# Weights that land where their low halves will lie, with their splitting spread over the first bodies

## The diff under test

Each weight is laid out on the host so that a partition's row is contiguous, and is loaded whole into the memory that its low half will take. SyncE issues the mask, the identity, x and context first and then all fourteen weights and the tables, with no waits between them; the three MLP weights follow after the second group's loads. ScalarE makes the high half straight from the landed weight (with the scale, or from int32), and VectorE or GpSimd overwrites the landed weight with the low half. These steps stand inside bodies -1 and 0, and TensorE waits for each weight at its first use. The selection table comes as bf16 from the host. In the norms of GpSimd only the second of two operations signals.

```diff
-        W = {n: (sb(f"{n}_hi", [P, NC, D], F32R), sb(f"{n}_lo", [P, NC, D], F32R)) for n in names}
+        for n in names + ["d_gate", "d_up", "d_down"]:
+            rows_, cols_ = (NHC, D) if n == "d_down" else (NC, HID) if n[0] == "d" else (NC, D)
+            with nc.sbuf_tensor(f"{n}_landed", [P, rows_ * cols_], I32 if n[0] == "d" else F32) as x:
+                landed_in[n] = x
+            lo = sb(f"{n}_lo", [P, rows_, cols_], F32R)
+            W[n] = (sb(f"{n}_hi", [P, rows_, cols_], F32R), lo)
...
 # SyncE
+            sp.dma_start(CD.t1[0:SEQ, 0:P].bitcast(I32), io["mask"].rearrange("b i j k -> b (i j k)")).then_inc(maskset_in, 16)
+            table(ident[:], "ident", ident_in)
+            load_x(0)
+            load_ctx(0)
+            weight("a_k")
+            weight("a_q")
+            table(rope[:], "rope", rope_in)
+            table(cols[:], "cols", cols_in)
+            weight("a_q_rot")
+            weight("a_k_rot")
+            weight("a_v")
+            weight("c_k")
+            table(decay[:], "decay", decay_in)
+            weight("a_gate")
+            sp.dma_start(bias[:], io["bias"].partition_broadcast(P)).then_inc(bias_in, 16)
...
+            weight("c_out")
             sp.wait_ge(dve_const, NDVE_CONST)
+            mask(0)
+            load_ctx(1)
+            load_x(1)
+            for n in D_NAMES:
+                weight(n)
+            mask(1)
...
 # TensorE, in each function that uses a weight first
+            def weights(u, *ns):
+                if not later(u):
+                    for n in ns:
+                        pe.wait_ge(w_at[n], LOW)
...
 # ScalarE
+            def weight_high(n):
+                act.wait_ge(w_at[n], LANDED)
+                if n == "a_v":
+                    act.wait_ge(w_centred, 3)
+                act.activation(flat(W[n][0]), landed(n), ACT.Copy, scale=SCALES.get(n, 1.0)).then_inc(w_at[n], 1)
...
 # VectorE, body
                     low(n, "ctx_T", "a_c_hi", flat(c_lo), flat(c_hi))
+                if beginning(k, -1):
+                    weight_low("a_k")
+                    weight_centred()
...
                     low(n, "x_T", "a_x_hi", flat(AB.x_lo), flat(AB.x_hi))
+                if beginning(k, -1):
+                    weight_low("a_q_rot")
+                    weight_low("a_k_rot")
+                    weight_low("a_v")
...
                     a_rotate(n, 2)
+                if beginning(k, 0):
+                    weight_low("d_gate")
...
+                if beginning(k, 0):
+                    weight_low("d_up")
                 if n is not None:
                     a_decay(n, 0, 0)
...
                     a_decay(n, 1, 0)
+                if beginning(k, 0):
+                    weight_low("d_down")
+                if n is not None:
                     a_decay(n, 1, 2)
...
 # GpSimd, norm
-                    pool.tensor_scalar(dst[:, s * D:(s + 1) * D], x[:, s, :], nm.negmean[:, s:s + 1], nm.rstd[:, s:s + 1],
-                                       ALU.add, ALU.mult).then_inc(S[n + "_xhat"].sem, 1)
+                    ins = pool.tensor_scalar(dst[:, s * D:(s + 1) * D], x[:, s, :], nm.negmean[:, s:s + 1], nm.rstd[:, s:s + 1],
+                                             ALU.add, ALU.mult)
+                ins.then_inc(S[n + "_xhat"].sem, 1)
```

More of the change, by code:

```diff
@@ L81, in group, with beginning @@
     return it if lives(it) else None
+def beginning(k, first):
+    return isinstance(k, int) and k == first
 FIRST, LOOP, REST = -1, 2, NG + (-1)
@@ L154, in build @@
                  "b_r", "b_k", "b_v", "c_q", "c_k", "c_v", "c_out"]
-        W = {n: (sb(f"{n}_hi", [P, NC, D], F32R), sb(f"{n}_lo", [P, NC, D], F32R)) for n in names}
-        W["d_gate"] = (sb("d_gate_hi", [P, NC, HID], F32R), sb("d_gate_lo", [P, NC, HID], F32R))
-        W["d_up"] = (sb("d_up_hi", [P, NC, HID], F32R), sb("d_up_lo", [P, NC, HID], F32R))
-        W["d_down"] = (sb("d_down_hi", [P, NHC, D], F32R), sb("d_down_lo", [P, NHC, D], F32R))
+        landed_in, W = {}, {}
+        for n in names + ["d_gate", "d_up", "d_down"]:
[4 more added lines that the diff above has]
+            W[n] = (sb(f"{n}_hi", [P, rows_, cols_], F32R), lo)
         decay = sb("decay", [P, H, P])
@@ L245, in build @@
         S = signals(
-            x_in=16, ctx_in=16, a_stats=2, a_aggr=2, a_small=2, a_rstd=1, a_xhat=2, a_x_hi=1, a_c_hi=1,
+            x_in=16, ctx_in=16, a_stats=2, a_aggr=2, a_small=2, a_rstd=1, a_xhat=1, a_x_hi=1, a_c_hi=1,
             a_th=1, a_sg=1, a_xb=1, a_qk=2, a_qv_hi=2, a_qv_lo=2, a_k_hi=1, a_k_lo=1,
@@ L250, in build @@
             a_grstd=NEWTON + 1, a_gsq=NEWTON, a_gprod=NEWTON, a_gsum=NEWTON, a_yg=1, a_y_hi=1,
-            b_stats=2, b_aggr=2, b_small=2, b_rstd=1, b_xhat=2, b_d=1, b_xr=2, b_xk=2,
+            b_stats=2, b_aggr=2, b_small=2, b_rstd=1, b_xhat=1, b_d=1, b_xr=2, b_xk=2,
             b_xr_hi=1, b_xr_lo=1, b_xk_hi=1, b_xk_lo=1, b_relu=1, b_k2_hi=1, b_k2_lo=1, b_x2=1,
-            mask_in=16, c_mask=1, c_kcols=1, c_stats=2, c_aggr=2, c_small=2, c_rstd=1, c_xhat=2, c_x_hi=1,
+            mask_in=16, c_mask=1, c_kcols=1, c_stats=2, c_aggr=2, c_small=2, c_rstd=1, c_xhat=1, c_x_hi=1,
             c_k_hi=1, c_k_lo=1, c_kv=2, c_q_hi=NC, c_q_lo=1, c_qv_hi=2, c_qv_lo=2, c_xb=1,
             c_part0=NC, c_part1=NC, c_rz=2, c_y_hi=1,
-            d_stats=2, d_aggr=2, d_small=2, d_rstd=1, d_xhat=2, d_x_hi=1,
+            d_stats=2, d_aggr=2, d_small=2, d_rstd=1, d_xhat=1, d_x_hi=1,
             d_th=NHC, d_a=NHC, d_h_hi=NHC, d_h_lo=NHC, d_down=NHC - 1, out_done=16,
         )
-        load = sem("load")
         decay_in = sem("decay_in")
[L264 to L268, removed]
+        w_at = {n: sem(f"{n}_at") for n in W}
+        LANDED = 16
+        HIGH, LOW = LANDED + 1, LANDED + 2
+        w_centred = sem("w_centred")
+        cols_in, rope_in, ident_in, bias_in, sel_in = sem("cols_in"), sem("rope_in"), sem("ident_in"), sem("bias_in"), sem("sel_in")
+        maskset_in = sem("maskset_in")
         mask_prep, mask_T, dve_const, act_const = sem("mask_prep"), sem("mask_T"), sem("dve_const"), sem("act_const")
         v_zero = sem("v_zero")
-        NLOAD, NDVE_CONST, NACT_CONST = 7, 10, 3
+        NDVE_CONST, NACT_CONST = 8, 3
         def flat(x):
@@ L288, in apart, with landed @@
             eng.sem_inc(stepped, 1)
-        stage = [AB.qk[:, 0], AB.qk[:, 1], CD.qk[:, 0], CD.qk[:, 1]]
-        wf = [flat(CD.p)[:, 512 * k:512 * k + 512] for k in range(4)]
-        SLOTS = len(stage)
         SCALES = {"a_out": 0.5, "b_v": 0.5, "c_q": 0.25}
[L295 to L312, removed]
+        D_NAMES = ["d_gate", "d_up", "d_down"]
+        centred = flat(CD.xb)
+        def landed(n):
+            return centred if n == "a_v" else landed_in[n][:]
         block = ctx.enter_context(nc.Block())
@@ L321, in _, with weight, table @@
         def _(sp):
[L322 to L326, removed]
+            def weight(n):
+                sp.dma_start(landed_in[n][:], io[n]).then_inc(w_at[n], LANDED)
+            def table(dst, n, landed):
+                sp.dma_start(dst, io[n]).then_inc(landed, 16)
             def load_x(u):
@@ L346, in store @@
                 sp.dma_start(io["out"][seqs(j)].rearrange("s p c -> p s c"), CD.xb[:]).then_inc(S["out_done"].sem, 16)
[L348 to L354, removed]
             def body(k):
@@ L366, in body @@
                     mask(n)
[L368 to L378, removed]
-            sp.wait_ge(dve_const, NDVE_CONST)
[L380 to L383, removed]
+            sp.dma_start(CD.t1[0:SEQ, 0:P].bitcast(I32), io["mask"].rearrange("b i j k -> b (i j k)")).then_inc(maskset_in, 16)
[13 more added lines that the diff above has]
+            sp.dma_start(bias[:], io["bias"].partition_broadcast(P)).then_inc(bias_in, 16)
+            weight("a_out")
+            weight("c_v")
+            weight("b_k")
+            weight("b_r")
+            weight("b_v")
+            weight("c_q")
+            table(flat(sel).bitcast(I32), "sel", sel_in)
+            weight("c_out")
+            sp.wait_ge(dve_const, NDVE_CONST)
+            mask(0)
[4 more added lines that the diff above has]
+            mask(1)
             for k in range(1, LOOP):
@@ L491, in a_v @@
             def a_v(u):
+                weights(u, "a_v")
                 bank = r.bank("v")
@@ L502, in a_gate @@
             def a_gate(u):
+                weights(u, "a_gate")
                 bank = r.bank("gate")
@@ L513, in a_q @@
             def a_q(u):
+                weights(u, "a_q")
                 bank = r.bank("q")
@@ L524, in a_q_rot @@
             def a_q_rot(u):
+                weights(u, "a_q_rot")
                 bank = r.bank("q_rot")
@@ L535, in a_k @@
             def a_k(u):
+                weights(u, "a_k")
                 bank = r.bank("k")
@@ L546, in a_k_rot @@
             def a_k_rot(u):
+                weights(u, "a_k_rot")
                 bank = r.bank("k_rot")
@@ L609, in a_out @@
             def a_out(u):
```

(174 more changed lines are left out.)

4 lines of the change are left out of this document (removed).

## What the kernel has to compute

```python
x = x + retention(layernorm(x), ctx, ctx, W_Q, W_K, W_V, g_w, g_b, out_w, out_b)  # 16 heads, rotary, decay mask, gate
x = x + channel_mix(layernorm(x), W_r, W_k, W_v, mu_r, mu_k)     # sigmoid(r) * (relu(k)**2 @ W_v.T)
x = x + cross_attention(layernorm(x), ctx, ctx, mask, Wq, bq, Wk, bk, Wv, bv, Wo, bo)  # 16 heads, softmax
x = x + gated_mlp(layernorm(x), w_gate, w_up, w_down)            # hidden 768, int32 weights * (1/127)
```

## Baseline

| what | value |
|---|---|
| median of 3 runs | 1707.54 us (1707.48 to 1708.52) |
| profiled execution, its own time | 1709.15 us |
| its span in the trace | 1707.3 us |
| TensorE matmuls busy | 1580.4 us (93%) |
| VectorE busy | 1366.3 us (80%) |
| ScalarE busy | 969.6 us (57%) |
| GpSimd busy | 965.0 us (57%) |
| HBM read, written | 25.47 MB, 8.39 MB |

### Profiler output for the unedited kernel

The page is one execution under the profiler, slowest core; times in us unless marked ns, Lnnn a source line. Parts: engine busy times, 40 slices in busy tenths (PEclk is TensorE's granted clock), DMA queues, the critical chain, the costliest instruction groups (busy, mean ns, idle before and its releaser), DMA issues.

```text
span 1707.3 us, 53088 instructions
## 1 busy us (share of the span) xinstructions
PE 1580.4 (93%) x18690; PEld 1469.6 (86%) x18690; DVE 1366.3 (80%) x2703; ACT 969.6 (57%) x1819; POOL 965.0 (57%) x1652
## 2 busy tenths in 40 slices
PE   0579999999999999999999999999999999999986
PEld 0468999999999999999999999999999999999975
DVE  5377888888888888888888888888888888888852
ACT  3145665655556565565665555566655556656542
POOL 4345655565566556555655655565565556556542
PEclk9789999999999999999999999999999999999997
DMA  6000000000000000000000000000000000000000
GB/s 213 13 14 8 21 19 19 12 13 19 12 19 19 19 13 12 19 14 17 19 19 18 6 19 19 12 19 19 19 6 19 19 12 19 19 19 6 7 7 14
DMA packets 33743, 34.26 MB, mean 20 GB/s; under 512 B 2289, under 2 KB 33201, under 8 KB 33585
## 3 DMA queue, kind: packets, MB, share of 16 engines
q1 hardware_dynamic: 33712, 33.86, 6.4%
HBM read 25.47 MB, written 8.39 MB: 20 GB/s over the span
## 4 chain that ended last, share of the span: by engine, by line
PE 75%; POOL 12%; ACT 5%; issue 4%; DVE 2%; DMA 1%; SPq 0%; ACTq 0%; POOLq 0%; DVEq 0%
PE bank L405 22%; PE bank L412 10%; PE bank L438 6%; PE bank L421 6%; PE bank L842 6%; PE bank L587 4%; PE bank L781 4%; POOL ab_k_lo L1754 3%; PE bank L428 3%; PE bank L850 3%; PE bank L452 3%; POOL ab_y L1768 2%; POOL cd_t L1695 2%; PE bank L473 2%; ACT ab_qv_hi L1028 2%
## 5 line engine op out<-in xcount | busy, mean ns | idle before, releaser
L1749 POOL TENSOR_TENSOR h_lo<-cd_t,h_hi 128x256 fp32r<-128x256 f32 x192 | 144.3, 765 | 268.3 <-ACT h_hi L1154 265.0
L1139 ACT ACTIVATE cd_p<-bank,kcols 128x512 f32<-128x512 f32 x256 | 188.2, 777 | 46.9 <-PE bank L763 46.9
L1368 DVE TENSOR_TENSOR ab_p<-bank,decay 128x512 f32<-128x512 f32 x256 | 161.5, 683 | 37.9 <-PE bank L587 35.9
L1439 DVE TENSOR_REDUCE mx<-bank 128x4 f32<-128x512 f32 x256 | 159.1, 684 | 35.9 <-PE bank L721 35.9
L1147 ACT ACTIVATE cd_t<-bank 128x256 f32<-128x256 f32 x192 | 73.1, 382 | 87.7 <-PE bank L412 84.1
L1707 POOL TENSOR_TENSOR cd_xb<-x,bias 128x512 f32<-128x512 f32 x32 | 41.8, 1307 | 130.4 <-DMA out_x<-cd_xb 130.4
L842 PE MATMUL bank<-d_down_hi,h_hi 128*128 128x256 f32 x384 | 114.0, 319 | 0.6 <-ACT h_hi L1154 0.6
L405 PE MATMUL bank<-cd_x_hi,d_gate_hi 128*128 128x256 f32 x384 | 107.0, 299 | 2.3 <-ACT cd_x_hi L1016 1.6
L1715 POOL TENSOR_TENSOR ab_p<-cd_p 128x512 f32<-128x512 f32 x64 | 83.0, 1297 | 34.2 <-DVE cd_p L1339 34.2
L405 PE MATMUL bank<-cd_x_hi,d_gate_lo 128*128 128x256 f32 x384 | 101.2, 285 | 0.0
L405 PE MATMUL bank<-cd_x_hi,d_up_lo 128*128 128x256 f32 x384 | 101.2, 285 | 0.0
(11 more groups left out here) (300 smaller groups left out, 5926.2 us busy)
## 6 DMA issues: line engine op xcount, KB each, us to landing
cin<-in_ctx SPq DMA_DIRECT2D x32, 256.0 KB, 2.7
xin<-in_x SPq DMA_DIRECT2D x32, 256.0 KB, 2.7
out_x<-cd_xb SPq DMA_DIRECT2D x32, 256.0 KB, 2.2
decay<-in_decay SPq DMA_DIRECT2D x1, 1024.0 KB, 7.8
bias<-in_bias SPq DMA_DIRECT2D x1, 512.0 KB, 4.6
ab_p<-in_sel SPq DMA_DIRECT2D x1, 512.0 KB, 5.7
cd_p<-in_d_gate SPq DMA_DIRECT2D x2, 256.0 KB, 2.9
cd_t<-in_d_up SPq DMA_DIRECT2D x2, 256.0 KB, 5.0
```

The lines of the kernel that those rows point to most:

```text
L1139: act.activation(flat(CD.p[:, g]), bank[:], ACT.Exp, bias=kcols[:, s, 1:2], scale=kcols[:, s, 0:1]).then_inc(r.drained(f"c_score{4 * s + g ...
L1368: dve.tensor_tensor(AB.p[:, g].rearrange("k c a q -> k c (a q)"), bank[:].rearrange("k (c n) -> k c n", c=NC), decay[:].rearrange("k (c h) ...
L1439: dve.tensor_reduce(mx[:].rearrange("q (c g) s a -> q g s c a", g=4)[:, g, s], bank[:].rearrange("q (c a k) -> q c a k", c=NC, a=2), AX_X, ...
L1749: pool.tensor_tensor(h_lo[:, i % 2, :], CD.t1[:, half_], raw(h_hi[:, i % 2, :]), ALU.subtract).then_inc(S["d_h_lo"].sem, 1)
```

## Timing with the edit

Faster: a run takes 1.5% less time than it did.

The changed kernel takes 1682.05 us (median of 4 runs, 1680.78 to 1682.82) against 1707.51 us before in the same runs (median of 4): ratio 0.9851, interval 0.9834 to 0.9868, which is 25.5 us saved. The forecast was 1673.5 us, 34 us saved.

The account below looks back on a forecast made before the run. TensorE was taken to set the loop's time, busy 1412.4 of 1440 us, so only the front could move. The sum 41 - 2.5 - 4.5 = 34 us saved gave 1673.5 us, range 1667 to 1682 us.

Parts of the forecast that it names:

- The term for body 0: Body 0: three wide splits, about 2.0 us each (6.1 us), partly swallowed by VectorE's idle 3.3 us; 4.5 us given back.
- The transposes should come near 10 us, 41 us earlier: Front: transposes of the first group's normalised x come near 10 us instead of 51.06, a gain of 41 us.
- x was taken to land near 6 us: Front: x lands near 6 us, after a few issues and about the 2.9 us of a first load.
- In body -1, I take 2.5 us: Body -1: VectorE waits for the value weights, then splits before the rotations at 0.68 us a weight; 2.5 us given back.
- a term of zero: Loop: its instructions stay alone except four signals on GpSimd, so nothing was added to the sum.
- The slower side: Loop: changed norm signals delay some 30 bodies by 1.4 us, 42 us, giving 1715 us; slower by over 0.2% 0.02.

## Looking back

### Why the prediction was right in its direction and wrong in its size

The main cause of the measured gain is that the first group's work no longer waits for the weights. Its transposes begin at 9.34 us instead of 51.06 us. With all splits put back ahead of body -1, and the loads still issued at once, they begin at 34.70 us, and that kernel saves 13.9 us against its own old kernel, where the changed one saves 25.5. So of the 41.7 us at the front, 16.4 come from the staging that is gone and the loads issued at once, and 25.4 from the overlap. At the last store 11.1 and 17.2 us of these are left.

The size came out wrong in two steps. The term for body 0, 4.5 us, had no part for TensorE's clock, and body 0 cost 7.5 us. The loop was taken at nothing, and it cost 2.7 us.

- **"The transposes should come near 10 us, 41 us earlier": right.** 9.34 us, 41.7 us earlier. Its two parts were each off, in opposite directions: x was taken to land near 6 us, and the statistics began at 4.71; from there to the transposes it took 4.6 us and not 4.0, because TensorE waited for the low half of the context from VectorE, and not for the norm:

```profile
4.71 0.75 DVE L1343 BATCH_NORM_STATS2 a_stats<-xin 128x6 f32<-128x256 f32 x2
...
9.34 1.12 PE L442 MATMUL bank<-ident,xh 128*128 128x128 f32 x4 [2.57 <-DVE c_lo L1354]
```

- **"In body -1, I take 2.5 us" for the wait for the value weights and the splits: right, with some luck in the number.** VectorE waited until 11.40 us for the value weights. The first product with the rotated query weights began at 14.29 us, and before the change here:

```profile
53.66 0.41 PE L405 MATMUL bank<-ab_x_hi,a_q_rot_hi 128*128 128x256 f32 x1
```

The lead is 39.4 us there, 2.4 less; in two more kernels with nearly the same body -1 the same wait cost 2.2 and 1.9 us. What followed was not in the sum. The lead fell to 37.9 us by the first product with the value weights (58.54 and 20.67 us), as the changed kernel's matmuls followed each other at 0.21 us instead of 0.12 until 17.7 us, and it was back at 39.3 us at the end of body -1, after the old kernel in its turn had been granted half the clock from 64.3 to 77.9 us. That the two cancelled is luck: in the two other kernels the lead at the end of body -1 was 37.2 and 40.9 us.
- **"In body 0, VectorE's idle 3.3 us swallows a part, and I take 4.5 us": wrong, and the largest miss.** Body 0 cost 7.5 us. The term was three splits of 2.0 us less 1.6 us that idle time would swallow. The three splits took 1.75, 1.73 and 1.75 us, 5.2 together, and the lead fell by 1.58, 1.64 and 1.66 us right behind them, 4.9 together. So the splits were taken too long and the idle time too useful, and the two errors nearly cancel: 4.9 against 4.5 us is luck. The idle time read from the two stretches of 100 to 120 us was no slack. Over 104 to 114 us of the old kernel VectorE was busy 9.81 of 10 us, in the chain; and the idle time behind that was spent waiting for matmuls that stood behind VectorE's own decay products. What the term lacked is the clock: TensorE was granted 0.50 from 75.8 to 89.4 us in the changed kernel, where it was 1.00 over the same work before. An attend group, 32 matmuls of the decayed scores with the values, took 1.93 us instead of 1.11. That is the other 2.9 us of the 7.8 lost between the transposes at 57.10 us and a late gate matmul at 89.48 us; ahead of that stretch body 0 had gained 0.3 us. With the three splits moved elsewhere this stretch took 24.55 us, as in the old kernel (24.56), against 32.38 us.
- **Whose is the lower clock?** It stays open. In all three executions profiled with the splits in body 0 it fell in this stretch; with them moved it stayed at 1.00 until 91.8 us. In the changed kernel TensorE had waited 2.89 us for VectorE just before, and 1.58 us at the same place in the old one. But with all splits at the front it had waited only 1.56 us, as with the three moved, and the clock fell there as well and cost 2.1 us. So the splits' waits don't fully explain it, and the 2.9 us beyond the 4.9 can't be put down to them for sure.
- **"The change leaves the loop's instructions alone", a term of zero: wrong by 2.7 us.** Every body of the loop became 0.10 us longer, 49.70 instead of 49.60 us from store to store, and TensorE, which was to set the time there, was busy 1407.85 instead of 1412.40 of the same 1440 us. The edit inside the loop, the dropped signals, is not the reason: with the signals put back the step stayed at 49.67 to 49.73 us. With seven small copies on ScalarE ahead of the loop, so that as many ScalarE instructions precede it as in the old kernel, the step was 49.60 us again. One instruction, ScalarE's high half of `cd_k`, waited 1.48 us instead of 1.39 for the same matmuls in every body from the second on. What it is about the place in the instruction stream was not found out.
- **The sum.** 41.7 - 2.4 - 7.5 + 0.6 (body 1) - 0.9 (first body of the loop) - 2.7 (loop) - 0.5 (end) = 28.3 us in the traces, 25.5 in the medians. No run was made on the 0.9 and the 0.5 us. The slower side, signals that delay each body by 1.4 us, did not come: the delay was 0.10 us and had another cause.

### What to carry to other kernels

When work is spread from a prologue into the first bodies, its price is read from the chain of those bodies: idle time of an engine that waits for an engine waiting for it swallowed 0.3 of 5.2 us here, so count nearly the full length of what is put in, and look for idle time that ends with a third engine's work: one wide split put behind the last of body -1's other splits, where VectorE then still waited 1.68 us for TensorE, stood in no one's way. But look at what the third engine runs: VectorE's wide splits beside GpSimd's small steps cost 2.7 us. Allow for TensorE's clock in the first bodies too, here 2.9 us in one of them. When only the prologue is changed, still compare the loop's step from store to store: 0.10 us a body made 2.7 us here.

### What the runs showed of the hardware that was not expected

- Seven more or fewer ScalarE instructions ahead of a loop of 109 changed one instruction's wait between 1.48 us (232 ahead) and 1.39 us (239 ahead) in every body from the second on, 2.7 us over the kernel, with the loop's own instructions alike.
- With two of the wide splits moved beside GpSimd's Newton steps, two GpSimd operations on 32 elements a partition took 1.55 and 1.64 us beside VectorE's splits of 1.76 and 1.79 us, and 0.24 and 0.25 us without them. The Trainium skill ("SBUF — State Buffer", section "Who interferes with whom") says that a VectorE instruction with two inputs in SBUF contends with a GpSimd instruction that reads SBUF; this trace agrees, and shows that the small operation pays nearly the whole length of the large one.
- TensorE's speed in the first body varied between three kernels with nearly the same body -1: the changed one, the one with the signals put back and the one with seven more ScalarE copies. Its matmuls of 256 columns were spaced 0.21 us until 17.7, 14.2 and 19.7 us, and 0.12 us from there on, while the granted clock in the rows was 1.00 throughout; so from 14 to 20 us they hold 35, 51 and 31 matmuls. Later the granted clock changed between 1.00 and 0.50 (2.4 and 1.2 GHz) at other moments in each. The end of body -1 moved by 3.7 us between them (39.3, 40.9 and 37.2 us of lead), though the first product with the rotated query weights had begun within 0.65 us. Two stretches of each, in this order (columns as in the earlier trace rows):

```profile
14.00:20.00 6.00, 5.71 (x35) 5.71 (x36) 3.81 (x5) 0.91 (x2) 3.30 (x2) 1.00 1.04 392
26.00:40.00 14.00, 9.07 (x121) 7.50 (x115) 8.60 (x14) 5.02 (x9) 4.69 (x4) 0.76 0.44 171
...
14.00:20.00 6.00, 6.00 (x51) 6.00 (x52) 4.76 (x6) 1.22 (x2) 4.48 (x4) 1.00 1.03 371
26.00:40.00 14.00, 8.06 (x104) 6.74 (x104) 7.94 (x13) 4.78 (x9) 4.96 (x6) 0.74 0.48 187
...
14.00:20.00 6.00, 6.00 (x31) 6.00 (x31) 3.25 (x4) 0.63 (x1) 3.01 (x2) 1.00 1.04 380
26.00:40.00 14.00, 10.27 (x121) 8.69 (x122) 7.37 (x12) 4.20 (x8) 5.05 (x4) 0.52 0.34 130
```
